# Rotary half-swap of the layers' queries and keys by transfers within SBUF, four residual slots, split weight transfers, other PSUM banks

## The edit

The product with the rotation matrix goes. Four transfers on SyncE's queue swap the halves of each head from `rr` to a new tile `rs`, for four chunks at a time, and the sign goes into the sine table. VectorE then multiplies and adds 1024 elements at a time, and GpSimd writes its cosine product straight into the result. `rr` gets eight slots, the residual tiles `yt` four in place of three; the shifted half of a tile is loaded back over its own slot (`hs` goes), `nb` is one instruction, and `yx` moves from GpSimd to ScalarE. The norms are summed four chunks at a time. Weight transfers are cut into pieces of 1024 or 1536 columns; five of the seven front weights wait for the fourth transpose. More PSUM banks are allowed to several products, and the costs and ranks of the plan are changed.

```diff
@@ _constants
-    tabs = [8.0 * np.cos(fr) * sc, 8.0 * np.sin(fr) * sc, np.cos(fr) / sc, np.sin(fr) / sc]
+    sg = np.concatenate([-np.ones(32), np.ones(32)])[None, :]
+    tabs = [8.0 * np.cos(fr) * sc, 8.0 * np.sin(fr) * sc * sg, np.cos(fr) / sc, np.sin(fr) / sc * sg]
@@ make_attention
-        r = base + b * 50.0
-        one = EVERY if b == 0 else [6, 7]
-        top = [4, 5, 6, 7] if b == 0 else [6, 7]
+        r = base + b * 40.0
+        one = EVERY if b == 0 else [6, 7, 5, 4, 3, 2, 1, 0]
+        top = [6, 7, 5, 4]
...
-            add("pe", "rot", l, b, ch, cost=mm_cost(512), rank=rr + 1, gets=(("rot", l, b, ch), 1, one))
-            add("dve", "rt2", l, b, ch, cost=1.3, rank=rr + 1, frees=[("rot", l, b, ch)])
-        add("pe", "ns", l, b, cost=mm_cost(512, 8), rank=q + 8, gets=(("ns", l, b), 1, one))
+        for g in range(2):
+            add("sp", "sw", l, b, g, cost=1.6, rank=q + 4 * g + 3, mb=0.5)
+            for w in range(2):
+                add("dve", "rt2", l, b, g, w, cost=1.8, rank=q + 4 * g + 4)
+        for g in range(2):
+            add("pe", "ns", l, b, g, cost=mm_cost(512, 4), rank=q + 4 + 4 * g, gets=(("ns", l, b, g), 1, one))
...
-                    gets=(("pvt", l, b, h), 1, [4, 5]) if i == 0 else None)
+                    gets=(("pvt", l, b, h), 1, [4, 5, 6, 7]) if i == 0 else None)
...
-                add("pool", "yx", t, cost=2.4, rank=rr - 6)
+                add("act", "yx", t, cost=1.0, rank=rr - 6)
@@ tensor_step
-            e.matmul(bank(("rot", l, b, ch)), rot[:, 128:256], AT[l]["rr"][:, s * 512:s * 512 + 512], start=True,
-                     stop=True).then_inc(*L.sig("rot", l, b, ch))
@@ vector_step, rt2
-            e.tensor_tensor(out=t2, in0=bank(("rot", l, b, ch)), in1=AT[l]["tab"][:, o:o + 512],
-                            op=ALU.mult).then_inc(*L.sig("rt1", l, b, ch))
...
-            e.tensor_tensor(out=dst, in0=t2, in1=AT[l]["t1"][:, (n % 2) * 512:(n % 2) * 512 + 512],
-                            op=ALU.add).then_inc(*L.sig("rt2", l, b, ch))
+            rs = vap(AT[l]["rs"], w * 512, [(1024, 2), (1, 512)])
+            e.tensor_tensor(out=rs, in0=rs, in1=vap(AT[l]["tab"], (b % 2) * 2048 + (1536 if w else 512), [(0, 2), (1, 512)]),
+                            op=ALU.mult).then_inc(*L.sig("rt1", l, b, g, w))
...
+            e.tensor_tensor(out=dst, in0=rs, in1=dst, op=ALU.add).then_inc(*L.sig("rt2", l, b, g, w))
@@ gpsimd_step
-            e.dma_start(out=fw[k][:, :], in_=W[k]).then_inc(*L.dma(f"D_fw{i}", "ldw", k))
+            if k not in ("kv", "q"):
+                L.wait_ge("tr0", 3)
+            for o in range(0, fw[k].shape[1], 1024):
+                e.dma_start(out=fw[k][:, o:o + 1024], in_=W[k][:, o:o + 1024]).then_inc(*L.dma(f"D_fw{i}", "ldw", k))
...
-            e.dma_start(out=AT[l]["wqkv"][:, :], in_=w_qkv[l]).then_inc(*L.dma("D_wqkv", "ldqkv", l))
+            for o in range(0, 12288, 1536):
+                e.dma_start(out=AT[l]["wqkv"][:, o:o + 1536], in_=w_qkv[l, :, o:o + 1536]).then_inc(*L.dma("D_wqkv", "ldqkv", l))
@@ sync_step
+        elif kind == "sw":
+            l, b, g = key
+            for ch in CHS[4 * g:4 * g + 4]:
+                L.wait_ge("qke", l, b, ch)
...
+            for r0 in range(0, 128, 32):
+                e.dma_start(out=AT[l]["rs"][r0:r0 + 32, :], in_=AT[l]["rr"][r0 ^ 32:(r0 ^ 32) + 32, g * 2048:g * 2048 + 2048]
+                            ).then_inc(*L.dma("D_sw", "sw", l, b, g))
...
         elif kind == "ldy":
-            if t >= 3:
-                L.wait_ge("sty1", l, t - 3)
-                L.wait_ge("nb", l, t - 3)
+            if t >= 4:
+                L.wait_ge("sty1", l, t - 4)
+                L.wait_ge("nb", l, t - 4)
...
-            e.dma_start(out=AT[l]["hs"][:, (t % 2) * 512:(t % 2) * 512 + 512], in_=y1_h[l][t * 128:t * 128 + 128, 512:1024]
-                        ).then_inc(*L.dma(f"D_hs{t % 2}", "ldh", l, t))
+            e.dma_start(out=yt_slot(l, t)[:, 512:1024], in_=y1_h[l][t * 128:t * 128 + 128, 512:1024]
+                        ).then_inc(*L.dma(f"D_hs{t % 4}", "ldh", l, t))
```

More of the change, by code:

```diff
@@ L138, in ready @@
                     return None
-                t = max(t, o.done + (0.0 if o.eng == s.eng and not (o.lag or o.mb) else 0.12))
+                if o.eng == s.eng and not o.mb and o.lag < 1.0:
+                    t = max(t, o.done - o.lag)
+                else:
+                    t = max(t, o.done + 0.12 + AFTER.get(o.eng, 0.0))
             for ev in s.behind:
@@ L406, in make_attention @@
             add("pool", "t1", l, b, ch, cost=1.15, rank=rr + 0.1)
-            add("pe", "rot", l, b, ch, cost=mm_cost(512), rank=rr + 1, gets=(("rot", l, b, ch), 1, one))
-            add("dve", "rt2", l, b, ch, cost=1.3, rank=rr + 1, frees=[("rot", l, b, ch)])
-        add("pe", "ns", l, b, cost=mm_cost(512, 8), rank=q + 8, gets=(("ns", l, b), 1, one))
-        add("act", "nr", l, b, cost=1.4, rank=q + 8, frees=[("ns", l, b)])
+        for g in range(2):
[4 more added lines that the diff above has]
+            add("pe", "ns", l, b, g, cost=mm_cost(512, 4), rank=q + 4 + 4 * g, gets=(("ns", l, b, g), 1, one))
+            add("act", "nr", l, b, g, cost=1.4, rank=q + 4 + 4 * g, frees=[("ns", l, b, g)])
         for n, ch in enumerate((0, 4, 1, 5, 2, 6, 3, 7)):
-            add("pe", "bc", l, b, ch, cost=mm_cost(512), rank=q + 10 + n * 0.1, gets=(("bc", l, b, ch), 1, one))
-            add("dve", "rn", l, b, ch, cost=0.7, rank=q + 10 + n * 0.1, frees=[("bc", l, b, ch)])
+            add("pe", "bc", l, b, ch, cost=mm_cost(512), rank=q + 6 + 4 * (n // 4) + n * 0.1, gets=(("bc", l, b, ch), 1, one))
+            add("dve", "rn", l, b, ch, cost=0.7, rank=q + 6 + 4 * (n // 4) + n * 0.1, frees=[("bc", l, b, ch)])
         for tt in range(4):
             for i in range(2):
-                add("pe", "v", l, b, tt, i, cost=mm_cost(512, 4), rank=q + 9 + tt, behind=begin,
+                add("pe", "v", l, b, tt, i, cost=mm_cost(512, 4), rank=q + 0.5 + tt, behind=begin,
                     gets=(("v", l, b, tt), 1, top) if i == 0 else None)
-            add("act", "ve", l, b, tt, cost=0.6, rank=q + 9 + tt, frees=[("v", l, b, tt)])
+            add("act", "ve", l, b, tt, cost=0.6, rank=q + 0.5 + tt, frees=[("v", l, b, tt)])
         for h in range(8):
@@ L591, in emit @@
     at = {}
-    for name, size in [("const", 3584), ("A", 33024), ("B", 33024), ("W1", 24576), ("W2", 45056), ("MX", 12288),
+    for name, size in [("const", 3648), ("A", 33024), ("B", 33024), ("W1", 24576), ("W2", 45056), ("MX", 12288),
                        ("ML", 40960), ("GE", 3072), ("YR", 12288), ("YB", 4096)]:
@@ L845, in tensor_step @@
                 i_.then_inc(*L.sig("qk", l, b, ch))
[L846 to L851, removed]
-            e.matmul(bank(("rot", l, b, ch)), rot[:, 128:256], AT[l]["rr"][:, s * 512:s * 512 + 512], start=True,
-                     stop=True).then_inc(*L.sig("rot", l, b, ch))
-        elif kind == "ns":
[L855 to L861, removed]
+        elif kind == "ns":
+            l, b, g = key
+            for ch in CHS[4 * g:4 * g + 4]:
+                L.wait_ge("sq", l, b, ch)
+            L.take(("ns", l, b, g))
+            for i, ch in enumerate(CHS[4 * g:4 * g + 4]):
+                i_ = e.matmul(bank(("ns", l, b, g))[0:16, :], sel[:, ch * 16:ch * 16 + 16], AT[l]["sqb"][:, i * 512:i * 512 + 512],
+                              start=i == 0, stop=i == 3)
+            i_.then_inc(*L.sig("ns", l, b, g))
         elif kind == "bc":
@@ L864, in tensor_step @@
             L.wait_ge("lds", l)
-            L.wait_ge("nr", l, b)
+            g = CHN[ch] // 4
+            L.wait_ge("nr", l, b, g)
             L.take(("bc", l, b, ch))
             e.matmul(bank(("bc", l, b, ch)), AT[l]["selt"][0:16, ch * 128:ch * 128 + 128],
-                     AT[l]["rn"][0:16, (b % 2) * 512:(b % 2) * 512 + 512], start=True, stop=True
+                     AT[l]["rn"][0:16, g * 512:g * 512 + 512], start=True, stop=True
                      ).then_inc(*L.sig("bc", l, b, ch))
@@ L1014, in vector_step @@
                             op1=ALU.mult).then_inc(*L.sig("xb", t))
+        elif kind == "nmr":
+            t, = key
+            L.wait_ge("rs0", t)
+            e.tensor_scalar(out=nmr0[:, t:t + 1], in0=mv0[:, 2 * t:2 * t + 1], scalar1=rsd0[:, t:t + 1], scalar2=-1.0,
+                            op0=ALU.mult, op1=ALU.mult).then_inc(*L.sig("nmr", t))
         elif kind == "kvn":
@@ L1175, in vector_step @@
                 L.wait_ge("tr1", l, t - 2)
[L1176 to L1185, removed]
+            if t < 2:
+                L.wait_ge("tr0" if l == 0 else "tr2", 14 + t)
+            e.tensor_scalar(out=AT[l]["nb"][:, (t % 2) * 1024:(t % 2) * 1024 + 1024],
+                            in0=yt_slot(l, t), scalar1=mv[:, 2 * t:2 * t + 1],
+                            scalar2=rsd[:, t:t + 1], op0=ALU.subtract, op1=ALU.mult).then_inc(*L.sig("nb", l, t))
         elif kind == "gbh":
@@ L1272, in scalar_step @@
```

(43 more changed lines are left out.)

148 lines of the change are left out of this document (69 added, 79 removed).

## What the kernel has to compute

```python
x = L0_attn_x; xn = _layernorm(x)                       # x: (8, 2048, 1024)
s = _L0_attn_ref(xn, ...)    # latent attention: kv_c = rms(xn @ W_kv), q_c = xn @ W_q, decoded to
                             # 16 heads of 64 + rope of 32, causal softmax over 2048 keys, @ W_o
g = _silu(_L0_ffn_ref(xn, ...))
x = x + s * g

def _layer(x, wqkv, qs, ksc, wo, lg, lb, w1, b1, w2, b2):   # two of them, one after the other
    h = shift_token(x)                    # second half of the columns from the token before
    q, k, v = jnp.split(h @ wqkv, 3, axis=-1)               # 8 heads of 64
    q = l2norm(q) * qs; k = l2norm(k) * ksc
    q = q * cos * scale + rotate_half(q) * sin * scale
    k = k * cos / scale + rotate_half(k) * sin / scale      # rotate_half: [-x2, x1]
    x = x + local_attention(q, k, v) @ wo                   # windows of 512, this and the one before
    h = layernorm(shift_token(x)) * lg + lb
    a, g = jnp.split(h @ w1 + b1, 2, axis=-1)               # 2730 each
    return x + (a * gelu(g)) @ w2 + b2
```

## The kernel as it stood

| | |
|---|---|
| median time, three runs | 2143.5 us |
| profiled execution, its own time | 2143.06 us |
| its span (slowest core; all 2126.7 to 2141.4) | 2141.4 us |
| TensorE (PE) busy | 1900.5 us, 89% |
| ScalarE (ACT) busy | 955.1 us, 45% |
| VectorE (DVE) busy | 833.1 us, 39% |
| GpSimd (POOL) busy | 424.4 us, 20% |
| mean granted clock of TensorE, this core | 0.950 |

### One profiled run, no edit

How to read it: one execution, slowest core, us unless ns; L and a number is a source line. 1 busy time by engine, 2 the same in 40 slices (tenths; PEclk the granted TensorE clock), 3 DMA queues, 4 the chain that set the end, 5 groups by cost and what they waited for, 6 DMA issues and landing times.

```text
span 2141.4 us, 27141 instructions; the slowest of 8 cores (2126.7 to 2141.4 us)
## 1 busy us (share of the span) xinstructions
PE 1900.5 (89%) x8418; PEld 788.1 (37%) x8586; DVE 833.1 (39%) x1451; ACT 955.1 (45%) x1375; POOL 424.4 (20%) x409
## 2 busy tenths in 40 slices
PE   0859988888889999999999998887999999999996
PEld 0323332222234444444444433232344444444432
DVE  1745466766442222212222276774432222222013
ACT  0535444554531377731277654565422677222101
POOL 1325362634221000000000062230011000000023
PEclk9989998888699999999999999996899999999998
DMA  9775322142689634444154133227599321662256
GB/s 184 188 165 154 97 68 89 47 106 60 153 172 186 116 79 121 127 82 79 30 131 119 48 94 104 69 74 163 137 193 156 97 86 49 143 115 54 65 164 219
DMA packets 159503, 245.32 MB, mean 115 GB/s; under 512 B 94026, under 2 KB 110938, under 8 KB 158212
## 3 DMA queue, kind: packets, MB, share of 16 engines
q1 hardware_dynamic: 142084, 170.17, 28.0%
q0 software_dynamic: 17280, 73.41, 20.6%
HBM read 239.32 MB, written 60.83 MB: 140 GB/s over the span
## 4 chain that ended last, share of the span: by engine, by line
PE 71%; DVE 8%; DMA 6%; ACT 5%; issue 5%; SPq 2%; POOL 2%; DVEq 0%; ACTq 0%; POOLq 0%
PE P L932 26%; PE P L947 13%; PE P L962 6%; PE P L976 5%; PE P L842 3%; PE P L890 3%; PE P L907 2%; PE P L878 2%; PE P L919 2%; DMA xs<-x 2%; PE P L986 2%; DMA yz<-y_h 2%; SPq L1630 1%; ACT pT L1394 1%; PE P L765 1%
## 5 line engine op out<-in xcount | busy, mean ns | idle before, releaser
L1452 ACT ACTIVATE mT<-P,negc 128x1024 bf16<-128x1024 f32 (+1 forms) x320 | 299.3, 983 | 64.0 <-PE P L962 62.3
L1440 ACT ACTIVATE gl<-P,cols 128x512 bf16<-128x512 f32 (+1 forms) x176 | 120.9, 687 | 446.6 <-PE P L932 430.8
L932 PE MATMUL P<-hB,w 128*128 128x512 bf16 x1349 | 299.8, 382 | 8.2 <-DVE mida L1217 2.9
L932 PE MATMUL P<-hA,w 128*128 128x512 bf16 x1349 | 298.9, 381 | 6.1 <-ACT gl L1440 4.6
L947 PE MATMUL P<-w,mida 128*128 128x512 bf16 x989 | 242.1, 379 | 3.1 <-DVE midb L1217 1.1
L1394 ACT ACTIVATE pT<-P,lgt 128x1024 bf16<-128x1024 f32 (+1 forms) x224 | 171.2, 790 | 107.6 <-PE P L890 54.5
L1217 DVE SCALAR_TENSOR_TENSOR mida<-P,cols,gl 128x512 bf16<-128x512 f32 x128 | 95.9, 750 | 315.5 <-ACT gl L1440 315.5
L932 PEld LDWEIGHTS P<-hB,w 128*128 128x128 bf16 x1376 | 134.6, 98 | 172.6 <-issue 13.6
L932 PEld LDWEIGHTS P<-hA,w 128*128 128x128 bf16 x1376 | 134.2, 98 | 169.6 <-issue 9.8
L1586 POOL DMA_DIRECT2D w<-w x88 | 46.9, 536 | 638.7 <-PE P L932 593.4
L962 PE MATMUL P<-qh,kh 96*128 96x512 bf16 (+3 forms) x640 | 161.5, 348 | 6.1 <-ACT mT L1452 4.3
(11 more groups left out here) (150 smaller groups left out, 2183.6 us busy)
## 6 DMA issues: line engine op xcount, KB each, us to landing
w<-w POOLq DMA_DIRECT2D x104, 512.0 KB, 7.2
y_h<-yt SPq DMA_DIRECT2D x32, 512.0 KB, 3.3
yw<-y_h SPq DMA_DIRECT2D x24, 512.0 KB, 3.9
y_h<-yw SPq DMA_DIRECT2D x24, 512.0 KB, 2.9
xs<-x SPq DMA_DIRECT2D x16, 512.0 KB, 5.9
yt<-x SPq DMA_DIRECT2D x16, 512.0 KB, 4.5
hs<-y_h SPq DMA_DIRECT2D x32, 256.0 KB, 3.7
yt<-y_h SPq DMA_DIRECT2D x16, 512.0 KB, 4.1
```

Of the source, the lines that this page charges most:

```text
L932: i_ = e.matmul(bank((kind, l, hh, m, sp)), FF[l]["w1"][:, n * 2048 + c * 256 + o:n * 2048 + c * 256 + o + 128], hcol(HT[1 - l], c, hh * 1 ...
L1440: e.activation(out=FF[l]["gl"][0:rows[1] - rows[0], n * 512:n * 512 + 512], in_=bank(tile, rows=rows), func=AF.Gelu, bias=lcol(l, "b1g", m ...
L1452: e.activation(out=FF[l]["mT"][:, n * 1024 + lo:n * 1024 + hi], in_=bank(("ms", h, qb, j), hi - lo, lo), func=AF.Exp, bias=negc[:, h:h + 1 ...
```

## Timing with the edit

The kernel now needs 5.9% less time.

| | before | after |
|---|---|---|
| median time | 2143.0 us | 2017.0 us |
| ratio, 95% interval | | 0.9409 [0.9366, 0.9452] |
| profiled execution, its own time | 2143.06 us | 2012.6 us |
| its span (slowest core) | 2141.4 us | 2011.0 us |
| PE busy | 1900.5 us, 89% | 1830.0 us, 91% |

The account below looks back on a forecast made before the run. TensorE, busy 1900.5 of 2141.4 us, was taken to bound the kernel. Start 18, split transfer 5, rotation products 20, waits 9, less swaps 5, gave 47 us; with perhaps 8 for the clock, 2088 us, range 2035 to 2145.

Parts of the forecast that it names:

- named waits: TensorE's waits in one attention stage on qf and kf additions, copy rr and yt; half in two stages saved, 9 us.
- All on TensorE, the bounding engine: Attention stages: the 20 us for 64 removed rotation products was counted as time of TensorE, taken to bound the kernel.
- Worth perhaps 8 more: Attention stages: a steadier TensorE may raise its clock there too, worth perhaps 8 us beyond the 47 us sum.
- of 22 us, 18 were to remain: Start: first product near 32 us instead of 54.5; 18 of 22 us counted, since moved weights gate later products.
- The 23 us counted for the weights, pieces included: Weight transfers: 18 us from holding back five at the start, 5 us from splitting the 3072 KB one into eight.
- The swaps were charged 5 us: Attention: added waits on the swaps, landing in 3 to 4 us on the queue where transposes stall, take 5 us back.
- Wider ones of equal volume, so it gains little: VectorE loses 32 multiplications of 685 ns per stage and gets wider ones of equal volume, so it gains little.

## Afterwards

### Why the prediction was wrong

It said 2088 us, in a range of 2035 to 2145, faster by over 2% at 0.58. The direction was right. The time is 2017 us, a gain of 126 us where 47 were summed and 55 forecast. The step that failed first is the sum itself: it took its gain from work removed, from named waits and from weights, and put the new plan at nothing.

**The main cause was not in the sum.** The time came from the plan, by which the program orders each engine's work and hands out PSUM banks. The new one allows more banks to the products of the attention stages, ranks their blocks 40 rather than 50 apart with the output products later, and assumes longer times from one engine to the next and slightly shorter ones within an engine. With the plan alone put into the kernel before, it took 2052.7 us, 0.9528 of the time, where the whole change has 0.9409. The two attention stages' idle time fell from 96 to 46 us by the plan alone, with all the old work in them. Taken back from the kernel after, the banks cost 1.7% (0.9569), ranks and assumed times together 3.2% (0.9713), the assumed times alone 2.4% (0.9632). The prediction spoke of slots, swaps and weights and never priced banks or ranks, though the diff had them.

**The attention stages: the place was right, the mechanism not.** "All on TensorE, the bounding engine" failed too. The 64 rotation products were put at 20 us because TensorE was busy 89% of the span. With the product put back into the kernel after, TensorE was busy some 15 us more (on cores whose traces have every record), and the kernel took 2020.3 us against 2017.0, which is within the intervals (0.9421 and 0.9409). In the stages where those products stand, TensorE was idle 50 of 311 and 46 of 287 us before, and held by the order of the work. But the 3 us are a balance: putting the product back also moved two waits, a 17.0 us one out of the first stage (9 us shorter) and a 9.6 us one into the second (12 us longer). And the product was not taken out of the kernel before by itself, so its worth under the old plan is not known.

**The waits.** Half of the named waits, 9 us in two stages, were to go. The five waits were 18.0 us in the first stage alone, so 9 us is half of one stage's; in the second they were some 5 us more. The idle time in the two stages fell from 96 to 65 us, 31 us. The forecast had taken the waits on slots one by one; the plan also reached waits on ScalarE and VectorE that it had not named (those of the scores and value sums on pT, 19.3 us in the first stage before, were 8.2 us with the plan alone).

**The clock.** "Worth perhaps 8 more" was mis-sized. The length of the two stages times the part of the clock that was withheld fell from 84 to 38 us, an estimate of at most 46 us. Idle time alone does not tell it. With the plan alone in the kernel before, six of the eight cores of the profiled execution were granted 0.81 for most of 162 us of the first attention stage (on one of them TensorE was busy 97% of 104 such microseconds), and took 282 to 285 us for the stage with 24 to 31 us idle; the two cores without this spell took 261 us at a mean of 0.94 with 33 and 36 us idle. Before and after had no such spell. It also lies on the slowest cores of the kernel without the longer assumed times (2076.0 us), so that kernel's price is read with it in; its six cores without it still end at 2051 to 2063 us against 1991 to 2011. What sets the spell off stays open. The Trainium skill, "TensorE: Matmul & The Clock Gate", Part 1, gives the penalty as the time at the lower clock times what is withheld; the products above are that sum, and no run here separates it from the idle time.

**The start.** The first product was to begin near 32 us and did at 34.3; of 22 us, 18 were to remain. But waits of 16.2, 12.2 and 4.4 us came right behind it, and the front ended at 267 us. With the weights whole and not held back these waits were gone, it ended at 266 us on the slowest core (some 6 us later than after's on the median core), the first product beginning at 53.5 us, and the kernel took 2015.1 us. The 23 us counted for the weights, pieces included, came to nothing in the kernel's time: some 6 us in the front, lost again to the 17.0 us wait behind a transpose in the first attention stage. The prediction saw that the later weights would gate and took 4 us off for it, a guess where a sum of the block's weights and products was called for.

**The swaps and VectorE.** The swaps were charged 5 us; transfers for product made no measurable difference, so nothing more can be told of that charge. "Wider ones of equal volume, so it gains little": the volume is equal, but VectorE's time for it is not. The multiplication went from 685 ns for 512 elements out of PSUM to a mean of 980 ns for 1024 in SBUF, 21.9 to 15.7 us in a stage; ten of the sixteen took 0.68 to 0.69 us, the six others 1.15 to 1.64 us, and why is not shown. The Trainium skill, "VectorE: DVE Perf Modes", Mode 2×_1P, has two results a cycle for 16-bit operands. Worked out with the 0.96 GHz and the some 150 cycles of overhead of its side-by-side comparison, 1024 elements take an estimated 0.69 us, which the ten agree with and the other six do not. That the kernel's time gains little by it held, as far as the kernel with the product back (0.9421) shows.

**What stays open.** The parts that were not run by themselves, four residual slots, GpSimd's scaling on ScalarE, eight raw slots, norms by four chunks, one instruction for the normalised tile, have together with the product and the weights what the plan leaves, 0.9409 over 0.9528 or 1.25%. Even that is in part the spell at 0.81: with the plan alone, the cores with a mean clock of 0.97 or more took 2018 to 2034 us in its four executions, the others 2043 to 2057. The last stage took 128 us after and 146 before, and between 127 and 143 in the other kernels, with no one part to which it goes.

### What to carry to other kernels

Where the order of the work is fixed ahead by a list of assumed costs, that order is a part of the kernel with a price of its own: here banks, ranks and three constants of 0.06 to 0.15 us gave 4.7% of 5.9%, and the reworked rotary step nothing that could be measured on top of them. An engine that is busy 89% of the span does not bound a stage in which it idles a sixth of the time; look at the stage's idle time and granted clock before work taken off it is counted in full. Look at them on several cores: the slowest core of a run may be slow by a spell at a lower clock that its neighbours did not have. When a diff changes a schedule's constants together with the work, price them apart, by putting the schedule alone into the old kernel.

### What the runs showed of the hardware

Transposes by DMA waited here while weights landed. At the start their issue held SyncE's queue 11.64 us for two with 1536 KB of weights asked for ahead of them, and 31.26 us with 5120 KB, all seven weights. In the first attention stage of the kernel after, twelve pieces of 256 KB were issued just before a transpose; the chain of waits has it land 19.96 us later, and TensorE was busy 29.2 of 50 us in that stretch, at a clock of 0.74. First the issue of the pieces in the timeline, then the chain, then the windows view:

```profile
451.91 6.72 POOL L1599 DMA_DIRECT2D w<-w  x12
...
453.85 19.96 DMA hB<-nb
...
450.00:500.00 50.00, 29.20 (x126) 9.41 (x126) 26.95 (x58) 24.56 (x39) 11.88 (x18) 0.74 0.80 169
```

Cutting weights into pieces thus did not let the transposes through here. But not every kernel with the pieces has the long wait: with the product put back and the same pieces, issued at other times, TensorE's longest wait in that stage was 2.6 us, and with whole weights 3.3 us.

The granted clock can stand between its two levels for long. With the plan alone in the kernel before, the windows view has it at 0.81 from 284 to 388 us on core 0 with TensorE busy 101.34 of 104 us, and at 1.00 on core 4 in the same microseconds. Core 0's first attention stage took 285 us, core 4's 261.
